# Sixteen batches of attention and a mixture of experts on one core: from stages with loops to one unrolled pipeline

## The chip, the cores and the metric

The kernel runs on one core of a Trainium2 chip. The metric is the device time of one execution in microseconds, as the median of several runs. A profile is one more execution, recorded instruction by instruction; its times are those of that execution.

## The reference

The input is `x`, 16 batches of 256 tokens of width 128, all in float32. It is normalised, passed through causal attention with 16 heads and an ALiBi slope, and through a mixture of eight experts; the two results are multiplied and added to `x`.

```python
xn = _layernorm(x, axis=-1)
q = _lora(x, Wq, Aq, Bq).reshape(B, T, H, DH).transpose(0, 2, 1, 3)
...
s = jnp.einsum('bhqd,bhkd->bhqk', q, k) / math.sqrt(DH)
s = s + alibi[None] + mask
p = jax.nn.softmax(s, axis=-1)
o = jnp.einsum('bhqk,bhkd->bhqd', p, v).transpose(0, 2, 1, 3).reshape(B, T, E)
...
for i in range(num_experts):
    mask = (indices == i).astype(x.dtype)[..., None]
    xi = x * mask
    h = jax.nn.relu(xi @ W1[i] + b1[i])
    out = out + (h @ W2[i] + b2[i])
...
g = _silu(_L0_ffn_ref(xn, ...))
x = x + s * g
```

Each token is routed to one expert by the argmax of `xn @ Wr + br`, and an expert that a token is not routed to still adds its constant, `relu(b1) @ W2 + b2`.

## The kernel before

The work is in stages. Each engine has one instruction stream, written out by hand, and they meet at semaphores.

*Projection.* `projection_steps` goes through the 16 batches, with a hardware loop over batches 4 to 7 and the rest written out. For a batch VectorE normalises two tiles of 128 tokens (`normalise`), TensorE transposes them (`turn`) and multiplies them by the query and key weights (L906) and the value and routing weights (L920). Queries and keys are split into three bf16 parts (ScalarE L528 and L535, VectorE L685, GpSimd L417), stored to HBM by SyncE (`store_parts`, L301) and, the third part, by GpSimd (L423), and loaded back as `q_stack` and `k_stack` (`load_stacks`, L309), four buffers deep. Beside the last eight batches the max pass of batches 0 and 1 runs (`early`).

*Attention.* `attention_steps` runs one step for each batch. A step has eleven units (`UNITS`), each a group of head pairs and one block of queries. The max pass computes scores in one orientation to find each row's maximum (TensorE L957 and L965, VectorE L694); the maxima are turned (`turn_max`) and stored as three more rows of `q_stack` (`load_max_rows`, L316), so that the second pass gives shifted scores (TensorE L988 and L996), which ScalarE exponentiates (L572) and TensorE multiplies by `v_diag` (`values`, L1035). Step i makes the scores of batch i and the max pass of batch i + 2, pair by pair in turns. At the end of a step ScalarE copies the sum out as `oT` (L587); the division and the output projection come in the next step. Two PSUM banks hold max scores and two hold scores: unit u waits until unit u - 2 of its kind has been read. Steps 14 and 15 have no max pass; there scores go two units ahead through four banks.

*Routing and experts.* In step 0 the slots of all tokens are worked out (`slot_of`), and in steps 0 to 3 GpSimd scatters the normalised tiles into HBM, one indirect DMA a tile, eight a step (`scatter`, L440). After step 4 (`EXPERTS_AFTER`) attention stops and 39 tiles of sorted rows go through their experts in a loop over `TURNS`: SyncE loads rows, TensorE turns them (L1124), ScalarE copies the tile's expert out of `w_all` into one of three `w_slot` (`copy_weights`, L600), TensorE makes the hidden layer (L1131), VectorE the rectifier in four operations (`relu`, L831), TensorE the output (L1140), VectorE copies it (`keep_y`, L839), and SyncE stores it. From then on GpSimd gathers expert rows, four or so a step (L446), and adds the constant row, ScalarE and VectorE make the gate, and GpSimd the residual.

Eight fixed banks of PSUM serve these uses by hand.

## Time and profile before

| what | us |
|---|---|
| median of 3 runs | 444.14 |
| lowest and highest | 444.05, 451.12 |
| the profiled execution | 448.91 |
| its span, first to last instruction | 447.1 |
| TensorE busy in it | 350.9 |
| VectorE busy in it | 241.9 |
| ScalarE busy in it | 211.3 |
| GpSimd busy in it | 159.6 |

The engines run side by side, so the busy times don't add up to the span. TensorE's busy time has its instructions' modelled ends, so a busy stretch need not be one at full rate. The mean granted TensorE clock over the span is 0.847 of full speed.

### The profile page before, as it was taken

Reading aid. Unit: us, or ns where it says so; the run is one execution under the profiler, and the core shown is the slowest. Engines: PE = TensorE matmul, PEld = TensorE weight load, DVE = VectorE, ACT = ScalarE, POOL = GpSimd, SP = SyncE. Lnnn points to the kernel's source line nnn. Section 1 sums busy time; section 2 is a strip of 40 time slices with the busy share of each in tenths; the row PEclk is TensorE's granted clock in tenths of the full one; section 3 lists DMA queues with packets and bytes.
Section 4 is the critical chain, followed back from the end, with each engine's and each line's share of the span. In section 5 each row is a group of like instructions: output and inputs, shape, how many; then the busy total and the mean of one; then the engine's idle time right before and its main releaser. Section 6 shows DMA issues by size and latency. Waiting matters only on the chain.

```text
span 447.1 us, 13302 instructions
## 1 busy us (share of the span) xinstructions
PE 350.9 (78%) x5048; PEld 231.5 (52%) x5048; DVE 241.9 (54%) x644; ACT 211.3 (47%) x416; POOL 159.6 (36%) x167
## 2 busy tenths in 40 slices
PE   6746959877538485979999998768797697898993
PEld 3324536542314242559999997343453353455662
DVE  3727467665324242638888876344564554668411
ACT  1415634352315242666666663334454354566762
POOL 2114534425543434029200001464742732625211
PEclk9765898886669586989999999666978968999998
DMA  8997875566214141512222221231212212220400
GB/s 230 176 305 219 259 225 170 147 192 195 80 58 156 62 164 53 168 36 58 70 70 66 69 65 51 84 101 28 89 46 63 95 34 69 84 75 5 149 27 24
DMA packets 55346, 48.29 MB, mean 108 GB/s; under 512 B 4600, under 2 KB 49272, under 8 KB 55296
## 3 DMA queue, kind: packets, MB, share of 16 engines
q1 hardware_dynamic: 52480, 41.29, 31.3%
q0 software_dynamic: 2816, 6.30, 4.6%
q8 instruction: 36, 0.59, 0.6%
q14 instruction: 14, 0.11, 0.1%
HBM read 25.29 MB, written 21.89 MB: 106 GB/s over the span
## 4 chain that ended last, share of the span: by engine, by line
PE 58%; DMA 9%; issue 8%; DVE 7%; SPq 6%; another core or an unknown queue 5%; ACT 5%; POOL 1%; ACTq 0%; POOLq 0%; DVEq 0%
PE bank L988 12%; PE bank L1035 11%; PE bank L1131 8%; PE bank L1140 8%; PE bank L996 6%; DMA qk_parts<-w_slots 4%; SPq L301 3%; DVE row_max L694 3%; ACT probs L572 3%; PE bank L1067 2%; SPq L309 2%; DMA k_stack<-qk_parts 2%; PE bank L965 2%; PE bank L1061 2%
## 5 line engine op out<-in xcount | busy, mean ns | idle before, releaser
L694 DVE TENSOR_REDUCE row_max<-bank 128x2 f32<-128x512 f32 (+3 forms) x176 | 110.4, 636 | 121.9 <-PE bank L965 78.2
L572 ACT ACTIVATE probs<-bank 128x512 f32<-128x512 f32 (+1 forms) x176 | 94.3, 558 | 132.5 <-PE bank L996 89.7
L988 PE MATMUL bank<-q_stack,k_stack 64*64 64x64 bf16 (+3 forms) x1024 | 85.1, 281 | 23.3 <-DVE row_max L694 11.9
L1035 PE MATMUL bank<-probs,v_diag 128*32 128x64 f32 (+3 forms) x1024 | 68.1, 353 | 33.4 <-ACT probs L572 21.5
L957 PE MATMUL bank<-k_stack,q_stack 54*64 54x64 bf16 (+3 forms) x1024 | 85.7, 283 | 10.8 <-DVE row_max L694 7.0
L988 PEld LDWEIGHTS bank<-q_stack,k_stack 64*64 64x64 bf16 x1024 | 50.6, 148 | 59.8 <-issue 32.5
L831 DVE TENSOR_SCALAR hT<-bank,w_slots 128x128 f32<-128x128 f32 x156 | 53.3, 404 | 18.5 <-PE bank L1131 18.3
L996 PE MATMUL bank<-cb 64*64 64x128 bf16 (+2 forms) x352 | 62.8, 343 | 0.0
L965 PE MATMUL bank<-cb 64*64 64x128 bf16 (+2 forms) x352 | 62.4, 348 | 0.3 <-issue 0.3
L957 PEld LDWEIGHTS bank<-k_stack,q_stack 54*64 54x64 bf16 x1024 | 49.6, 149 | 13.2 <-DVE row_max L694 8.9
L446 POOL DMA_INDIRECT xn_all<-expert_rows,slot_of x32 | 30.6, 956 | 70.2 <-DMA expert_rows<-y_slot 62.0
L1035 PEld LDWEIGHTS bank<-probs,v_diag 128*32 128x32 f32 x1024 | 21.3, 117 | 65.2 <-ACT probs L572 33.9
L600 ACT ACTIVATE w_slots<-w_all 128x1036 f32 x39 | 41.6, 1067 | 24.1 <-PE bank L1140 23.1
L1131 PE MATMUL bank<-xnT_slot,w_slots 128*128 128x128 f32 x312 | 42.7, 281 | 1.4 <-ACT w_slots L600 1.4
L1140 PE MATMUL bank<-w_slots,hT 128*128 128x128 f32 x312 | 41.5, 276 | 0.5 <-DVE hT L831 0.5
L1131 PEld LDWEIGHTS bank<-xnT_slot,w_slots 128*128 128x128 f32 x312 | 39.3, 198 | 1.7 <-issue 1.6
L1140 PEld LDWEIGHTS bank<-w_slots,hT 128*128 128x128 f32 x312 | 37.9, 192 | 0.9 <-DVE hT L831 0.7
L440 POOL DMA_INDIRECT sorted_rows<-xn_all,slot_of x32 | 31.1, 971 | 18.5 <-DVE slot_of L779 9.5
L427 POOL TENSOR_TENSOR v_diag<-v_all,cf 128x512 f32<-128x512 f32 x16 | 16.7, 1042 | 55.0 <-PE bank L1035 55.0
L417 POOL TENSOR_TENSOR w_slots<-w_slots 128x512 bf16<-128x512 f32 x16 | 18.6, 1162 | 45.3 <-ACT w_slots L535 43.5
L459 POOL TENSOR_TENSOR v_all<-v_all,xn_all 128x256 f32<-128x256 f32 x15 | 10.9, 725 | 65.1 <-DVE xn_all L807 49.3
L906 PE MATMUL bank<-xnT_slot,w_eff 128*128 128x256 f32 x64 | 31.1, 618 | 0.0
(114 smaller groups left out, 433.8 us busy)
## 6 DMA issues: line engine op xcount, KB each, us to landing
qk_parts<-w_slots SPq DMA_DIRECT2D x32, 192.0 KB, 2.7
q_stack<-qk_parts SPq DMA_DIRECT2D x32, 192.0 KB
k_stack<-qk_parts SPq DMA_DIRECT2D x32, 192.0 KB
w_all<-w_experts SPq DMA_DIRECT2D x8, 514.0 KB
qk_parts<-w_slots SPq DMA_DIRECT2D x32, 128.0 KB, 2.9
sorted_rows<-zeros SPq DMA_DIRECT2D x1, 2496.0 KB, 20.0
xn_slot<-sorted_rows SPq DMA_DIRECT2D x39, 64.0 KB, 1.8
expert_rows<-y_slot SPq DMA_DIRECT2D x39, 64.0 KB, 1.5
```

The lines of the kernel that those rows point to most:

```text
L440: pool.indirect_dma_start(xs_dram[:, :], bass.IndirectOffsetOnAxis(slot_of[:, n:n + 1], axis=0), xn_all[:, n, :], None).then_inc(S["scatte ...
L572: act.activation(probs[:, u, 0:w], score_bank(i, r, u)[:, 0:w], ACT.Exp).then_inc(S["exp_done"], 1)
L600: act.activation(w_slot[r], w_all[:, bass.ds(e, 1), :].rearrange("p o f -> p (o f)"), ACT.Copy).then_inc(S["w_done"], 1)
L694: dve.tensor_reduce(row_max[r][:, n, pairs[0]:pairs[-1] + 1], bank[first_bank + (u + r) % 2][:, 0:ln_u * len(pairs)].rearrange("p (c k) -> ...
L831: last = dve.tensor_scalar(hT[:, r, c, :], bank[r][:, c * P:(c + 1) * P], w_slot[r][:, WE + c:WE + c + 1], w_slot[r][:, WE + NC_H + c:WE + ...
L957: pe.matmul(bank[first_bank + (u + r) % 2][to, c * ln_u:(c + 1) * ln_u], q[rows, p, n::NBLK], blocks(k[rows, p, :], 0, n + 1), start=(c == ...
L965: last = pe.matmul(bank[first_bank + (u + r) % 2][to, 0:ln_u * len(pairs)].rearrange("p (c k) -> p c k", k=ln_u)[:, :, n::n + 1], ident_b[ ...
L988: pe.matmul(score_bank(b, r, u)[rows, c * ln_u:(c + 1) * ln_u], k[rows, p, kb::NBLK], blocks(q[rows, p, :], kb, NBLK), start=(c == 0), sto ...
L996: last = pe.matmul(score_bank(b, r, u)[rows, 0:ln_u * len(pairs)].rearrange("p (c k) -> p c k", k=ln_u)[:, :, 0::n + 1], ident_b[rows, row ...
L1035: last = pe.matmul(by_block[:, :, kb:NBLK], v_diag[r][:, kb, p, :], probs[:, w, c * ln_u:(c + 1) * ln_u], start=(kb == 0 and g == 0), stop ...
L1131: last = pe.matmul(bank[r][:, c * P:(c + 1) * P], w_slot[r][:, c * P:(c + 1) * P], xsT_slot[:, r, :], start=(c == 0), stop=True, skip_grou ...
L1140: last = pe.matmul(bank[3 + r][:, 0:D], hT[:, r, c, :], w_slot[r][:, HID + c * D:HID + (c + 1) * D], start=(c == 0), stop=(c == NC_H - 1))
```

## The change

The stages become one pipeline, and all loops are written out.

- Before the first step all 32 tiles are normalised (eight on VectorE, 24 on ScalarE), transposed and kept (`xnT_all`), and routed. Only batches 0 to 3 are projected. Slots are worked out and ten tiles scattered there, twelve more in step 0 and ten in step 1. The max pass of batches 0 and 1 follows the routing.
- Step i makes the scores and values of batch i, the max pass of batch i + 2, the query and key projection of batch i + 4 and the value projection of batch i + 2.
- From unit 2 of step 2 on, every second unit but unit 0 also takes one expert tile, five a step, up to step 9. Rows are loaded and turned four tiles at a time. The rectifier is one operation on VectorE, a maximum with -b1. What this leaves out, and what the experts not chosen add, is in a constant row of each expert (`CROW`), made by `constant_rows` in step 1 and `spread_rows` in step 2, copied along with the weights (1156 columns where 1036 were) and added in `keep_y`.
- From step 10 on GpSimd gathers nine tiles a step; eight chunks of four tiles are gated.
- PSUM becomes two rings and one fixed bank: four banks that VectorE empties, three that ScalarE empties, one for the values. `bank_uses` lists all uses in TensorE's order, and each use waits until the bank's last one has been emptied. Every score unit, also in steps 14 and 15, goes through the ring of three.
- SyncE stores the third part too. The 2.5 MB of zeros are issued after the parts of batches 0 and 1, where they stood ahead of them, and all eight experts are loaded in step 0.

The core of the diff, with what each engine does in a step:

```diff
-LN_GROUPS = (slice(0, NT // 4), slice(NT // 4, NT // 2), slice(NT // 2, NT))
+LN_GROUPS = (slice(0, NT // 4), slice(NT // 4, NT))
...
+PROBS = 6
...
+AHEAD = 4
+TURN_O, PROJECT, TURN_MAX, TURN_BACK, VALUES_OF, OUT = 1, 2, 4, 6, 7, 9
+FIRST_PLACE = 2 * NU + 2
+PLACES = [divmod(FIRST_PLACE + 11 * t // 5, NU) for t in range(SLOT_TILES + 1)]
+TILE_AT = {place: t for t, place in enumerate(PLACES)}
...
+CHUNK = 4
+CHUNKS = NT // CHUNK
+FIRST_GATHER = PLACES[SLOT_TILES][0] + 1
+GATHERED = {FIRST_GATHER: 9, FIRST_GATHER + 1: 18, FIRST_GATHER + 2: 27, FIRST_GATHER + 3: NT}
+GATE_AT = {divmod(FIRST_GATHER * NU + 8 + 5 * c, NU): c for c in range(CHUNKS)}
...
+SCATTERED_BEFORE, SCATTERED = 10, {0: 22, 1: NT}
...
+    for i in range(NB):
+        for u in range(NU):
+            act.append(("scores", i, u))
+            if i + 2 < NB:
+                vec.append(("max", i + 2, u))
+            if i > 0 and u == TURN_O:
+                vec.append(("o_tok", i - 1))
+            if i + AHEAD < NB and u == PROJECT:
+                vec.append(("qk", i + AHEAD))
+            if i + 1 < NB and u == TURN_MAX:
+                act.append(("nmax", i + 1))
+            if i > 0 and u == TURN_BACK:
+                act.append(("o2T", i - 1))
+            if i + 2 < NB and u == VALUES_OF:
+                act.append(("v", i + 2))
+            if i > 0 and u == OUT:
+                act.append(("s", i - 1))
...
+            if (i, u) in TURN_AT:
+                act.append(("rows", TURN_AT[i, u]))
+            if (i, u) in TILE_AT:
+                t = TILE_AT[i, u]
+                if t < SLOT_TILES:
+                    vec.append(("hidden", t))
+                if t > 0:
+                    vec.append(("y", t - 1))
+    vec.append(("o_tok", NB - 1))
+    act += [("o2T", NB - 1), ("s", NB - 1)]
+    return {key: (n % 4, n // 4) for n, key in enumerate(vec)}, {key: (n % 3, n // 3) for n, key in enumerate(act)}
...
+        vec_bank, act_bank, pv_bank = banks[0:4], banks[4:7], banks[7]
...
+        def wait_vec_full(eng, *key):
+            k, use = VEC[key]
+            eng.wait_ge(vec_full[k], use + 1)
+            return vec_bank[k], vec_empty[k]
...
+            for b in (0, 1):
+                for part in range(3):
+                    store_part(b, part)
             sp.wait_ge(S["zero_src"], 1)
             sp.dma_start(xs_dram.rearrange("(p r) d -> p r d", p=P),
                          zeros[:, :].unsqueeze(1).to_broadcast([P, SLOT_TILES, D])).then_inc(S["zeros_out"], 16)
             load_stacks(0)
+            for part in range(3):
+                store_part(2, part)
             load_stacks(1)
+            for part in range(3):
+                store_part(3, part)
             load_stacks(2)
+            load_stacks(3)
+            load_max_rows(0)
...
+            for i in range(NB):
+                for u in range(NU):
+                    if u == 0 and STACKS <= i + 3 < NB:
+                        load_stacks(i + 3)
+                    if i == 0 and u in (2, 3):
+                        for e in range(4):
+                            load_expert(4 * (u - 2) + e)
+                    if u == TURN_MAX + 1 and i + 1 < NB:
+                        load_max_rows(i + 1)
+                    if u == TURN_MAX + 2 and i + AHEAD < NB:
+                        for part in range(3):
+                            store_part(i + AHEAD, part)
+                    if (i, u) == (2, 0):
+                        load_rows(0)
+                        load_rows(1)
+                    if (i, u) in ROWS_AT:
+                        load_rows(ROWS_AT[i, u])
+                    if TILE_AT.get((i, u), 0) > 0:
+                        store_y(TILE_AT[i, u] - 1)
...
             for i in range(NB):
+                if i + 1 < NB:
+                    spread_v(i + 1)
+                if i + AHEAD < NB:
+                    third_part(i + AHEAD)
+                if i in SCATTERED:
+                    scatter(SCATTERED.get(i - 1, SCATTERED_BEFORE), SCATTERED[i])
+                if i == FIRST_GATHER:
                     for r in range(3):
+                        pool.wait_ge(S[f"y_out{r}"], 16 * (SLOT_TILES // 3))
+                for c in range(CHUNKS - 1):
+                    if ADDED_IN[c] == i:
+                        add_x(c, slice(CHUNK * c, CHUNK * (c + 1)))
+                if i in GATHERED:
+                    gather(GATHERED.get(i - 1, 0), GATHERED[i])
...
+            def normalise(n):
+                act.wait_ge(S["nmr_done"], 2)
+                act.activation(xn_all[:, n, :], x_all[:, n, :], ACT.Identity, bias=nmr[:, n:n + 1], scale=rstd[:, n:n + 1]).then_inc(S["xn_act"], 1)
...
+            def copy_weights(t):
+                e = act.value_load(tile_expert[0:1, t:t + 1], min_val=0, max_val=E - 1)
+                if t >= 3:
+                    wait_vec_emptied(act, "y", t - 3)
+                act.activation(w_slot[t % 3], w_all[:, bass.ds(e, 1), :].rearrange("p o f -> p (o f)"), ACT.Copy).then_inc(S["w_done"], 1)
...
+            for i in range(NB):
                 for u in range(NU):
                     n, pairs, ln_u = lens(u)
+                    w, g = ln_u * len(pairs), i * NU + u
+                    if g >= PROBS:
+                        act.wait_ge(S["pv_ps"], (g - PROBS) // NU * NPV + PV_OF[(g - PROBS) % NU] + 1)
+                    bank, emptied = wait_act_full(act, "scores", i, u)
+                    act.activation(probs[:, g % PROBS, 0:w], bank[:, 0:w], ACT.Exp).then_inc(emptied, 1)
+                    if i + AHEAD < NB:
+                        if u == PROJECT:
+                            first_part(i + AHEAD)
+                        if u == PROJECT + 3:
+                            second_part(i + AHEAD)
+                    if i + 1 < NB and u == TURN_MAX:
+                        max_rows(i + 1)
+                    if i > 0 and u == TURN_BACK:
+                        out_o2T(i - 1)
+                    if i + 2 < NB and u == VALUES_OF:
+                        keep_v(i + 2)
+                    if i > 0 and u == OUT:
+                        out_s(i - 1)
+                    if (i, u) == (2, 1):
+                        act.wait_ge(S["tile_expert_done"], 1)
+                        act.wait_ge(S["b1_done"], 1)
+                        act.wait_ge(S["experts_in"], 16 * E)
+                        for h in range(2):
+                            wait_vec_emptied(act, "crow", h)
+                        copy_weights(0)
+                    if (i, u) in TURN_AT:
+                        turn_rows(TURN_AT[i, u])
+                    if TILE_AT.get((i, u), SLOT_TILES) + 1 < SLOT_TILES:
+                        copy_weights(TILE_AT[i, u] + 1)
+                    if (i, u) in GATE_AT:
+                        gate_tanh(GATE_AT[i, u])
...
+            def relu(t):
+                k, use = VEC["hidden", t]
+                dve.wait_ge(vec_full[k], use + 1)
+                dve.wait_ge(S["w_done"], t + 1)
+                dve.tensor_tensor(hT[:, t % 2], vec_bank[k][:, :].rearrange("p (c k) -> p c k", c=NC_H),
+                                  w_slot[t % 3][:, NB1:CROW].unsqueeze(2).to_broadcast([P, NC_H, P]), ALU.max).then_inc(vec_empty[k], 1)
+            def keep_y(t):
+                bank, emptied = wait_vec_full(dve, "y", t)
+                wait(dve, f"y_out{t % 3}", 16 * (t // 3))
+                dve.tensor_tensor(y_slot[:, t % 3, :], bank[:, 0:D], w_slot[t % 3][:, CROW:WB], ALU.add).then_inc(emptied, 1)
...
+            def begin_vec(*key):
+                k, use = VEC[key]
+                if use > 0:
+                    pe.wait_ge(vec_empty[k], use)
+                return vec_bank[k], vec_full[k]
...
+            def constant_rows():
+                pe.wait_ge(S["experts_in"], 16 * E)
+                pe.wait_ge(S["b1_cols_done"], NC_H)
+                bank, full = begin_vec("crow")
+                for e in range(E):
+                    for c in range(NC_H):
+                        pe.matmul(bank[0:E, 0:D], b1_cols[:, e, c, :], w_all[:, e, W2 + c * D:W2 + (c + 1) * D], start=(e == 0 and c == 0), stop=False)
+                pe.matmul(bank[0:E, 0:D], ones_f[0:E, 0:E], b2_sb, start=False, stop=True).then_inc(full, 1)
...
+            turn(0)
+            pe.wait_ge(S["w_eff_done"], 1)
+            project(0)
+            project(1)
+            project_v(0)
+            project_v(1)
+            turn(1)
+            project(2)
+            project(3)
+            route(0)
+            route(1)
+            for g in range(2, NB // 2):
+                turn(g)
+                if g > 2:
+                    route(g - 1)
+            route(NB // 2 - 1)
+            count_in_tiles()
+            count_before()
+            pe.wait_ge(S["const_rows_in"], 16 * 4)
+            for u in range(NU):
+                max_scores(0, u)
+            for u in range(NU):
+                max_scores(1, u)
+                if u == 2:
+                    turn_max(0)
...
+                    if i > 0 and u == TURN_O:
+                        turn_o(i - 1)
+                    if i + AHEAD < NB and u == PROJECT:
+                        project(i + AHEAD)
+                    if i + 1 < NB and u == TURN_MAX:
+                        turn_max(i + 1)
+                    if i > 0 and u == TURN_BACK:
+                        turn_o_back(i - 1)
+                    if i + 2 < NB and u == VALUES_OF:
+                        project_v(i + 2)
+                    if i > 0 and u == OUT:
+                        out_project(i - 1)
+                    if (i, u) == CROW_AT:
+                        constant_rows()
+                    if (i, u) == CROW_SPREAD_AT:
+                        spread_rows(0)
+                        spread_rows(1)
+                    if (i, u) in TURN_AT:
+                        turn_rows(TURN_AT[i, u])
+                    if (i, u) in TILE_AT:
+                        t = TILE_AT[i, u]
+                        if t < SLOT_TILES:
+                            hidden(t)
+                        if t > 0:
+                            output(t - 1)
```

## Rows read from the trace of the kernel before

**Rows 1.** The page, part 1: busy time and share of the span of each engine.

```profile
PE 350.9 (78%) x5048; PEld 231.5 (52%) x5048; DVE 241.9 (54%) x644; ACT 211.3 (47%) x416; POOL 159.6 (36%) x167
```

**Rows 2.** One source line, L587: the copies that end the attention steps.

```profile
L587 ACT ACTIVATE oT<-bank x16: 597/597/597, 117.9 to 438.7; 128x512 f32<-128x512 f32 x16
```

**Rows 3.** Windows between those copies, core 0: stretch, its length, busy time by engine.

```profile
0.00:92.20 92.20, 67.56 (x532) 39.38 (x532) 51.97 (x167) 36.77 (x87) 33.31 (x41) 0.81 0.79 219
...
117.90:183.60 65.70, 42.03 (x754) 22.52 (x754) 23.38 (x51) 22.63 (x45) 26.24 (x27) 0.73 0.33 111
183.60:195.10 11.50, 10.77 (x250) 6.41 (x250) 7.77 (x19) 7.43 (x17) 1.03 (x1) 1.00 0.28 91
195.10:275.10 80.00, 77.25 (x667) 76.20 (x667) 60.91 (x195) 49.93 (x81) 17.41 (x7) 0.98 0.21 61
...
295.60:395.10 99.50, 76.91 (x1488) 42.54 (x1484) 54.18 (x108) 47.85 (x96) 48.96 (x57) 0.84 0.21 66
395.10:418.80 23.70, 21.73 (x502) 13.08 (x504) 17.63 (x39) 15.63 (x34) 7.66 (x9) 1.00 0.23 72
418.80:429.90 11.10, 11.10 (x178) 6.97 (x178) 1.93 (x4) 7.91 (x16) 2.49 (x3) 1.00 0.29 87
429.90:438.70 8.80, 8.70 (x148) 5.55 (x148) 0.78 (x2) 6.82 (x16) 1.45 (x2) 1.00 0.06 17
438.70:447.10 8.40, 1.81 (x10) 1.14 (x10) 1.63 (x4) 0.95 (x2) 1.44 (x2) 0.75 0.10 32
```

**Rows 4.** Windows of GpSimd's scatters alone (L440): steps 1 to 3, step 4.

```profile
117.90:183.60 65.70, 23.14 (x24) 0.73 0.33 111
183.60:195.10 11.50, 0.00 (x0) 1.00 0.28 91
```

**Rows 5.** Windows of GpSimd's gathers alone (L446): steps 6 to 11, steps 12 and 13.

```profile
295.60:395.10 99.50, 22.98 (x25) 0.84 0.21 66
395.10:418.80 23.70, 0.00 (x0) 1.00 0.23 72
```

**Rows 6.** Timeline, 108 to 118 us: start, duration, engine, line, idle before and releaser.

```profile
113.09 0.95 POOL L440 DMA_INDIRECT sorted_rows<-xn_all,slot_of  x1 [0.30 <-issue]
114.08 0.28 PE L957 MATMUL bank<-k_stack,q_stack 54*64 54x64 bf16 x2 [1.14 <-issue]
...
115.66 0.69 DVE L694 TENSOR_REDUCE row_max<-bank 128x4 f32<-128x512 f32 x1 [5.22 <-remote]
```

**Rows 7.** Groups by line: busy time, mean ns of one, idle time before and releasers.

```profile
L572 ACT ACTIVATE probs<-bank 128x512 f32<-128x512 f32 (+1 forms) x176 | 94.3, 558 | 132.5 <-PE bank L996 89.7 <-remote 42.5
...
L600 ACT ACTIVATE w_slots<-w_all 128x1036 f32 x39 | 41.6, 1067 | 24.1 <-PE bank L1140 23.1 <-issue 1.0
...
L685 DVE TENSOR_TENSOR w_slots<-bank,w_slots 128x512 f32<-128x512 f32 x16 | 11.0, 688 | 27.6 <-ACT w_slots L528 27.6
...
L594 ACT ACTIVATE xnT_slot<-bank 128x128 f32<-128x128 f32 x39 | 10.6, 271 | 1.9 <-PE bank L1124 1.9
...
L638 DVE BATCH_NORM_STATS2 stats<-x_all 128x6 f32<-128x128 f32 x32 | 6.6, 278 | 5.0 <-DMA x_all<-x 5.0
```

**Rows 8.** Timeline, 102 to 104 us, VectorE: one operation of the routing.

```profile
102.58 0.43 DVE L777 TENSOR_TENSOR hT<-hT,onehot_b 128x256 f32<-128x256 f32 x1
```

**Rows 9.** DMA issues: size in KB and median us from issue to landing.

```profile
sorted_rows<-zeros SPq DMA_DIRECT2D x1, 2496.0 KB, 20.0
```

**Rows 10.** Timeline, 73.5 to 76.2 us, TensorE: one batch's projection.

```profile
73.80 1.91 PE L906 MATMUL bank<-xnT_slot,w_eff 128*128 128x256 f32 x4
75.64 0.70 PE L920 MATMUL bank<-w_v,xnT_slot 128*64 128x72 f32 x16
```

**Rows 11.** Chain, 203 to 208 us: one expert tile in the loop.

```profile
203.35 0.11 PE bank L1124
203.46 0.89 PE bank L1140 x8
204.35 0.89 PE bank L1131 x8
```

1094 lines of the change are left out of this document (462 added, 632 removed).

## Prediction

> **What bounds the kernel now.** I read the page for the engines' shares, then cut the span at the sixteen copies that end an attention step, and asked for the chain and the timeline in the stretches that stood out. No engine is full over the whole span: TensorE 78%, VectorE 54%, ScalarE 47% [rows 1]. The steps end at the copies of `oT` [rows 2], and between these cuts the stretches differ [rows 3]. The first 92.2 us load, normalise and project all sixteen batches before the first step. Step 4 takes 11.5 us and steps 12 and 13 23.7 us together; steps 1 to 3 take 65.7 us, and steps 6 to 11 99.5 us. The expert stage is 80.0 us with TensorE busy for 77.25.
>
> What sets the slow steps apart is GpSimd's indirect transfers: 24 scatters in the 65.7 us, none in step 4 [rows 4], 25 gathers in the 99.5 us, none in steps 12 and 13 [rows 5]. The loss is (65.7 - 3 x 11.5) / 24 = 1.30 us for a scatter and (99.5 - 6 x 11.5) / 25 = 1.22 us for a gather. One transfer holds GpSimd for 0.95 us and 0.30 us of issue, so the loss is about the length of the burst. Inside a burst TensorE emits two to four matmuls and then idles 1.14 us with nothing visible to wait for, and VectorE waits 5.22 us for its next scores [rows 6]. In such stretches the granted clock averages 0.73 and 0.84, in undisturbed steps 1.00 [rows 3].
>
> **The opening.** Before the first step the new kernel normalises all tiles, transposes and routes them, projects only batches 0 to 3, and makes the max pass of batches 0 and 1. VectorE needs 32 x 0.278 us of statistics [rows 7] after x has come; with the rest of its work the second group's scales are ready at about 23 us. ScalarE then has 24 x 0.271 us of normalising (nearest row: its copy of one tile), and ten 512-wide copies of 0.60 us, six for the transposes and four for the parts [rows 2, 7]: 13 us with hand-overs, to some 36.5. Routing is some eight VectorE operations of about 0.43 us [rows 8], ten tiny ones and three hand-overs between engines, together 10 us: slots at 46.5. VectorE takes them in its order before the 22 maxima, 22 x 0.69 = 15 us [rows 6], so the first scores could stand at 62. Ten scatters start at 46.5 as well. With TensorE halted they push the max passes back by 10 x 1.27 = 12.7 us less what four PSUM banks buffer; I take 11 and get 73 us. Below stands 62 (the bursts hidden), above 82: SyncE now puts the 2.5 MB of zeros, 20.0 us to landing [rows 9], ahead of the first stack loads, and behind these are queued the parts of batches 2 and 3, two more loads and the first max rows.
>
> **Projection inside the steps.** Twelve batches project in steps 0 to 11. The two 256-wide products take 1.84 us until the value products begin, and these 0.70 us with the last one's drain [rows 10]: 2.3 us of TensorE a step, plus three copies on ScalarE (1.6 us) and one subtraction of 0.69 us on VectorE [rows 7]. A step had 11.5 us. The last step, without max pass and with scores two units ahead, takes 8.8 us, which I take as TensorE's work alone, so up to 2.7 us of the 11.5 are gaps. Bounds for a step with projection: 11.5 (hidden) to 13.8; I take 13.2, since the gaps lie between short units and the products are one block. The third part's store leaves GpSimd's queue (16 issues) for SyncE's; SyncE then waits there for GpSimd, and behind it stand the expert stores and the next stack loads. Their price is nothing while a step lasts longer than issue and landing, and it rises only if GpSimd is late.
>
> **Expert tiles inside steps 2 to 9.** A tile is 0.89 + 0.89 + 0.11 = 1.90 us of TensorE [rows 11]; 39 in eight steps make 9.3 us a step. TensorE's own work is then 8.8 + 2.3 + 9.3 = 20.4 us. ScalarE has 7.43 us (step 4 [rows 3]) + 1.6 + 4.9 weight copies of 1.067 x 1156/1036 = 1.19 us + 0.75 for rows = 15.6. VectorE has 7.77 + 0.69 + 4.9 x (0.69 for one 512-wide maximum + 0.28 for a 128-wide sum, as the statistics [rows 7]) = 13.2. TensorE stays last. Bounds: 20.4 with every gap filled, 11.5 + 2.3 + 9.3 = 23.1 with none. I take 21.8: tiles stand in units 2, 4, 6, 8 and 10, where the value products wait for an exponential too, so that a tile covers the wait behind it and not the one just before. Eight steps: 174.4 (163 to 185).
>
> **Added and removed.** The rows of constants are 66 matmul records at 0.89/8 = 0.111 us, 7.4 us in step 1, and four of 512 columns in step 2, 1.8 us; before, two matmuls and work on GpSimd beside the experts did this. The first rows come from HBM only in step 2 behind four stack loads on SyncE, so TensorE waits some 3 us at unit 1 (0 to 6). Together 12.2 us, none hidden. The loops vanish at no gain, as the chain runs through them without a gap [rows 11]. The waits of the two PSUM rings replace the old ones. TensorE's queue holds everything behind a full bank, but four and three banks leave two units of slack, where two banks left one: nothing, or -0.2 us a step, which is inside the bounds above.
>
> **Indirect transfers.** The count is the same, 32 and 32: ten scatters in the opening, twelve from the middle of step 0, ten from the middle of step 1, nine gathers a step from step 10. At 1.27 us those in the steps cost 54 x 1.27 = 68.6 us. Bounds: 0.6 (if the denser bursts fall on waits for the gates, which need the same gathers) to 1.5 us, that is 32 to 81.
>
> **The sum**, in the profiled execution: opening 73; steps 0 and 1 2 x 13.2; steps 2 to 9 174.4; steps 10 and 11 2 x 13.2; steps 12 and 13 2 x 11.5; steps 14 and 15 20.5 (were 19.9, now without the longer look-ahead); end 8.4 as now [rows 3]; constants and first rows 12.2; transfers 68.6. Total 432.9 against 447.1. With the 1.8 us around the span, 434.7 against 448.91. The median of the runs is 444.14, so 444.14 x 434.7 / 448.91 = 430 us.
>
> **Rivals.**
> *The weight copies get in the way of the exponentials (slower).* On ScalarE's queue a copy of 1.19 us now stands between two exponentials, with a read of the tile's expert before it. In its favour: exponentials already wait 89.7 us for TensorE and TensorE's value products for them [rows 7], a tight ring. Against it: after a unit's scores ScalarE needs 0.60 + 1.19 and some 0.3 us of hand-overs, 2.1, while TensorE has values and tile, 2.3, to do. It decides when the copy and its read last 0.2 us longer than I think; each tile would then cost the copy, 39 x 1.19 = 46 us: 476 us.
> *The transfers cost half.* If TensorE's halt is not tied to the number of transfers, the 64 cost 0.63 us each, and 40 us go: 390 us. For it: with four banks a halted TensorE can catch up on work waiting for it. Against it: 1.30 and 1.22 us held for bursts of eight and of four. The Trainium skill speaks for this rival: SBUF — State Buffer, "Who interferes with whom", says that only VectorE and GpSimd share ports and that "PE and ACT never wait on anyone". The trace does not bear it out as it stands: TensorE idles 1.14 us at a time in the bursts [rows 6] and in no step without them. By that rule alone the halts would need another cause that the change might remove.
> *Nothing is hidden (no change).* Expert steps of 23.1 (+10 us), projection at 13.8 (+2), zeros ahead of the stacks (+9): 451 us. For it: the zeros take 20.0 us to land [rows 9], and merged work shares rings in strict order. Against it: 2.7 us of gaps a step.
>
> **How the numbers follow.** Forecast 0.50, its own range 415 to 440; half cost 0.18; nothing hidden 0.20; copies in the way 0.12. A measurement of this kernel tells 2% from no change, here 435.3 and 453. Faster: 0.40 of the forecast and the 0.18, 0.58. Same: 0.10 and 0.17 of the third, 0.27. Slower: 0.12 and 0.03, 0.15. The range reaches from the upper part of the half-cost case to just past the third, 396 to 456, which leaves out about 2 in 10.
>
> **What would show it.** The first exponential near 73 us; steps 2 to 9 at 20.4 to 23.1 us with the granted clock at 1.00 and TensorE's share above 90%; steps 0, 1 and 10 to 13 with halts as long as GpSimd's bursts; SyncE not waited for outside unit 1 of step 2. The forecast is wrong if exponentials in steps 2 to 9 start late with a weight copy just before them, if the first scores wait for `q_stack` or `k_stack`, or if a halt per transfer is far from 1.27 us.

## Result: slower by 4.6%, and the profile after

The kernel after takes 468.91 us (median of 10 runs, 467.01 to 469.71), the kernel before 449.14 us (median of 10, 444.05 to 451.12). The ratio is 1.046, with a 95% interval of 1.042 to 1.050. The forecast of 430 us lies on the other side of the kernel before, and the measured time lies outside the range of 396 to 456 us. The profiled execution after took 468.46 us, its span 466.3 us. Some executions of this kernel are disturbed, and ratios and verdicts use the undisturbed ones alone.

The page, part 1, of the kernel after, which answers to [rows 1]:

```profile
PE 382.6 (82%) x5178; PEld 259.5 (56%) x5178; DVE 212.3 (46%) x483; ACT 218.0 (47%) x381; POOL 110.5 (24%) x113
```

TensorE counts as busy for 32 us more than before, though the change adds only the products of the constant rows, some 10 us. Part of the rest is products that last longer than before, as will be seen.

The windows of the kernel after, cut at the same sixteen copies of `oT` (now L625), answer to [rows 3]. The first is the opening up to the first exponential, which starts at 70.89 us; then step 0, step 1, step 2, step 3, step 4, steps 5 to 9, steps 10 to 13, step 14, step 15 and the end. Behind a stretch and its length stand busy time and instructions (x) of TensorE, of its weight loads, of VectorE, ScalarE and GpSimd, then the granted clock, the DMA share and GB/s.

```profile
0.00:70.90 70.90, 53.11 (x373) 40.63 (x377) 35.51 (x116) 22.40 (x49) 19.18 (x25) 0.66 0.68 197
70.90:98.80 27.90, 16.14 (x250) 8.55 (x247) 10.54 (x27) 7.59 (x16) 12.74 (x13) 0.72 0.52 190
98.80:133.90 35.10, 27.58 (x340) 16.59 (x340) 8.77 (x19) 9.09 (x18) 11.85 (x12) 0.78 0.33 98
133.90:161.10 27.20, 26.62 (x358) 18.47 (x362) 15.16 (x30) 17.18 (x27) 2.19 (x2) 0.94 0.19 54
161.10:186.30 25.20, 23.59 (x358) 17.56 (x358) 13.34 (x28) 15.65 (x24) 2.20 (x2) 1.00 0.30 89
186.30:212.00 25.70, 24.09 (x362) 18.02 (x366) 13.34 (x28) 16.21 (x25) 2.20 (x2) 1.00 0.33 98
212.00:339.10 127.10, 119.03 (x1765) 88.77 (x1769) 65.99 (x139) 76.03 (x119) 11.00 (x10) 0.99 0.29 86
339.10:434.30 95.20, 68.36 (x1074) 36.70 (x1072) 42.92 (x84) 38.26 (x76) 44.37 (x43) 0.78 0.28 81
434.30:445.90 11.60, 11.21 (x166) 6.70 (x168) 3.99 (x7) 7.53 (x15) 3.60 (x3) 1.00 0.09 26
445.90:457.50 11.60, 11.10 (x160) 6.33 (x160) 0.78 (x2) 7.08 (x15) 0.45 (x1) 1.00 0.09 24
457.50:466.30 8.80, 1.80 (x10) 1.14 (x10) 1.97 (x5) 0.95 (x2) 0.72 (x1) 0.76 0.10 30
```

The first exponential, from the timeline of ScalarE:

```profile
70.89 1.57 ACT L595 ACTIVATE probs<-bank 128x512 f32<-128x512 f32 x3 [3.45 <-PE bank L1006]
```

Against the terms of the sum:

| stretch | forecast, us | measured, us | difference |
|---|---|---|---|
| opening | 73 | 70.9 | -2.1 |
| steps 0 and 1 (projection, constant rows, 22 scatters) | 61.7 | 63.0 | +1.3 |
| steps 2 to 9 (expert tiles) | 179.2 | 205.2 | +26.0 |
| steps 10 to 13 (32 gathers) | 90.0 | 95.2 | +5.2 |
| steps 14 and 15 | 20.5 | 23.2 | +2.7 |
| end | 8.4 | 8.8 | +0.4 |

The expert steps are the miss. Steps 3 to 9 last 178.0 / 7 = 25.4 us each, outside even my bounds of 20.4 and 23.1, at a granted clock of 0.99 to 1.00: nothing was throttled. Three things can be read in them.

The waits of TensorE in the kernel after: line, releaser, total, how many, the longest.

```profile
PE bank L998 <- DVE rem L674: 11.3, 7, 1.6
```

In seven steps a score product waits 1.6 us for VectorE's `remainder`, the subtraction that empties the projection's bank. The timeline of step 4 shows the place:

```profile
192.03 0.69 DVE L812 TENSOR_TENSOR hT<-bank,w_slots 128x512 f32<-128x512 f32 x1 [2.38 <-PE bank L1098]
192.93 0.29 DVE L818 TENSOR_TENSOR y_slot<-bank,w_slots 128x128 f32<-128x128 f32 x1 [0.20 <-PE bank L1106]
...
193.45 0.69 DVE L702 TENSOR_REDUCE row_max<-bank 128x2 f32<-128x512 f32 x1 [0.23 <-PE bank L986]
...
194.16 0.68 DVE L674 TENSOR_TENSOR rem<-bank,parts 128x512 f32<-128x512 f32 x1
194.99 0.33 PE L998 MATMUL bank<-q_stack,k_stack 64*64 64x192 bf16 x2 [1.61 <-DVE rem L674]
```

The max pass of unit 4 takes the fourth bank after the projection's, which is the same bank. VectorE empties it in program order only in unit 3, behind the tile's rectifier, the tile's sum and the maximum of unit 3.

Second, the value products of the kernel after in step 15 (each row covers two units), and the exponentials beside the second row:

```profile
447.66 0.64 PE L1049 MATMUL bank<-probs,v_diag 128*32 128x256 f32 x8
449.03 1.12 PE L1049 MATMUL bank<-probs,v_diag 128*32 128x256 f32 x8
450.88 0.91 PE L1049 MATMUL bank<-probs,v_diag 128*32 128x192 f32 x8
453.01 0.79 PE L1049 MATMUL bank<-probs,v_diag 128*32 128x192 f32 x8
...
448.87 0.98 ACT L595 ACTIVATE probs<-bank 128x512 f32<-128x512 f32 x2 [0.45 <-PE bank L1006]
```

Eight products of one shape last 0.64 us or 1.12 us. The long groups begin with only the first of their two exponentials done and stand for the second: the one at 449.03 us begins 0.16 us after its second exponential, which lasts 0.60 us. No idle time is listed there, so this wait counts as busy time. That is where part of the 32 us comes from.

Third, ScalarE is not late. The weight copies last what I expected, and almost no time is idle ahead of them:

```profile
L586 ACT ACTIVATE w_slots<-w_all 128x1156 f32 x39 | 45.5, 1167 | 4.9 <-issue 3.0
```

### The profile page after: what moved, and what is told of

It is laid out like the page before. It is cut to its first block, busy times and chain, and to the rows that moved or that the text cites. A ratio compares the mean times of both kernels' runs of the same rounds, so it can differ in the third digit from the quotient of the medians.

```text
span 466.3 us, 12674 instructions
## 1 busy us (share of the span) xinstructions
PE 382.6 (82%) x5178; PEld 259.5 (56%) x5178; DVE 212.3 (46%) x483; ACT 218.0 (47%) x381; POOL 110.5 (24%) x113
## 4 chain that ended last, share of the span: by engine, by line
PE 74%; issue 9%; DVE 6%; another core or an unknown queue 5%; ACT 3%; DMA 1%; SPq 1%; DVEq 0%; ACTq 0%
PE bank L998 13%; PE bank L1049 12%; PE bank L1098 8%; PE bank L1106 8%; PE bank L928 6%; PE bank L1006 5%; PE bank L1082 3%; PE bank L942 3%; PE bank L1068 2%; PE bank L978 2%; PE bank L935 2%; ACT probs L595 2%; PE bank L1118 2%; PE bank L919 1%
## 5 line engine op out<-in xcount | busy, mean ns | idle before, releaser
L1049 PE MATMUL bank<-probs,v_diag 128*32 128x64 f32 (+3 forms) x1024 | 76.7, 327 | 19.0 <-issue 15.3
L986 PE MATMUL bank<-cb 64*64 64x128 bf16 (+2 forms) x352 | 59.5, 334 | 0.3 <-issue 0.3
L1006 PE MATMUL bank<-cb 64*64 64x128 bf16 (+2 forms) x352 | 57.1, 318 | 2.4 <-issue 2.4
L438 POOL TENSOR_TENSOR parts<-rem,parts 128x512 bf16<-128x512 f32 x16 | 18.5, 1158 | 165.2 <-ACT parts L522 165.2
L812 DVE TENSOR_TENSOR hT<-bank,w_slots 128x512 f32<-128x512 f32 x39 | 27.0, 692 | 54.1 <-PE bank L1098 54.1
L586 ACT ACTIVATE w_slots<-w_all 128x1156 f32 x39 | 45.5, 1167 | 4.9 <-issue 3.0
L445 POOL TENSOR_TENSOR v_diag<-v_ring,cf 128x512 f32<-128x512 f32 x16 | 17.2, 1073 | 126.4 <-PE bank L1049 126.4
L1098 PE MATMUL bank<-xsT_slot,w_slots 128*128 128x128 f32 x312 | 43.9, 285 | 0.0
L1098 PEld LDWEIGHTS bank<-xsT_slot,w_slots 128*128 128x128 f32 x312 | 39.2, 195 | 7.2 <-issue 7.2
L928 PE MATMUL bank<-xnT_all,w_eff 128*128 128x256 f32 x64 | 31.6, 633 | 1.8 <-ACT xnT_all L510 1.8
L533 ACT ACTIVATE nmaxT<-bank 24x512 bf16<-24x512 f32 x16 | 9.4, 587 | 32.1 <-PE bank L1059 29.6
```

Of the source, the lines that this page charges most:

```text
L586: act.activation(w_slot[t % 3], w_all[:, bass.ds(e, 1), :].rearrange("p o f -> p (o f)"), ACT.Copy).then_inc(S["w_done"], 1)
L928: last = pe.matmul(bank[:, n * T:(n + 1) * T], w_eff[:, n, :], by_block, start=(n == 0), stop=True, skip_group_check=True)
L986: last = pe.matmul(bank[to, 0:ln_u * len(pairs)].rearrange("p (c k) -> p c k", k=ln_u)[:, :, n::n + 1], ident_b[rows, rows], mask_qk[rows] ...
L1006: last = pe.matmul(bank[rows, 0:ln_u * len(pairs)].rearrange("p (c k) -> p c k", k=ln_u)[:, :, 0::n + 1], ident_b[rows, rows], mask_kq[row ...
L1049: last = pe.matmul(by_block[:, :, kb:NBLK], v_diag[b % 2][:, kb, p, :], probs[:, (b * NU + w) % PROBS, c * ln_u:(c + 1) * ln_u], start=(kb ...
L1098: last = pe.matmul(bank[:, c * P:(c + 1) * P], w_slot[t % 3][:, c * P:(c + 1) * P], xsT_slot[:, t // 4 % 2, t % 4, :], start=(c == 0), sto ...
```

## Experiments

Eleven kernels change the kernel after, four the kernel before, where the text says so. Steps are cut at the copies of `oT` throughout.

**1. The late bank.** On VectorE, `remainder` moves to the end of unit 2.

```diff
-                    if u == PROJECT + 1 and i + AHEAD < NB:
-                        remainder(i + AHEAD)
...
                         if t > 0:
                             keep_y(t - 1)
+                    if u == PROJECT and i + AHEAD < NB:
+                        remainder(i + AHEAD)
```

> VectorE empties the projection's bank one unit earlier (remainder at the end of unit 2, behind that unit's tile, instead of in unit 3). Theory 'late bank': the wait of 1.6 us that TensorE shows in each of steps 2 to 9 ahead of a score product, released by remainder, goes; steps 2 to 9 fall from 25.6 to about 24.0, total 469 to 456. Theory 'full TensorE' (the products add up to the step, the wait only collects slack that another bank would show): steps stay at 25.0 or more, total 465 or more. Theory 'weight copies': no change, 468 to 469.

Measured: 463.8 us (463.28 to 464.91, ratio 1.032, 1.025 to 1.039). Windows of steps 3 to 9:

```profile
163.70:332.90 169.20, 165.08 (x2477) 122.82 (x2481) 91.99 (x195) 107.90 (x168) 15.40 (x14) 1.00 0.31 92
```

A step falls from 25.4 to 24.2 us, so the late bank cost 1.2 us a step. TensorE now counts as busy for 165.08 of 169.20 us. The rest of the miss is in what counts as busy. The total of 456 was not reached, since the stretches with transfers (steps 0 and 1, and 10 to 13) came out 4 us longer.

**2. Short weight copies.** From the fourth tile on only the 132 columns of biases and constant rows are copied.

```diff
-                act.activation(w_slot[t % 3], w_all[:, bass.ds(e, 1), :]...
+                c0 = 0 if t < 3 else NB1
+                act.activation(w_slot[t % 3][:, c0:WB], w_all[:, bass.ds(e, 1), c0:WB]...
```

> From the fourth tile on, ScalarE copies only the 132 columns of biases and constant rows into the tile's slot (not the 1024 of weights, so the experts' products use the wrong expert's weights): a copy falls from 1.17 to about 0.25 us. Theory 'weight copies in the way of the exponentials' (the rival of the prediction): 36 x 0.9 us go, total about 436. Theories 'full TensorE' and 'late bank': 466 to 469, steps 2 to 9 within 0.4 us of 25.6.

Measured: 468.25 us (465.15 to 469.38). The group of the copies (379 ns in the mean), and the windows of steps 3 and 4, which are as they were:

```profile
L587 ACT ACTIVATE w_slots<-w_all 128x132 f32 (+1 forms) x39 | 14.8, 379 | 5.5 <-issue 3.8
```

```profile
161.90:187.10 25.20, 23.59 (x358) 17.56 (x358) 13.34 (x28) 11.34 (x24) 2.20 (x2) 1.00 0.30 89
187.10:212.80 25.70, 24.09 (x362) 18.01 (x366) 13.34 (x28) 11.94 (x25) 2.20 (x2) 1.00 0.34 98
```

ScalarE loses 4.3 us of work a step and the step loses none. The rival "copies in the way" is out.

**3. A quarter of each tile's products.**

```diff
-                for c in range(NC_H):
+                for c in range(1):
                     last = pe.matmul(bank[:, c * P:(c + 1) * P], w_slot[t % 3]...
```

and the same in `output`.

> Each expert tile runs one of its four hidden products and one of its four output products (the experts' output is incomplete), so 6 x 0.22 = 1.33 us of TensorE less for each of 39 tiles; all copies, waits and VectorE's work stay. Theory 'full TensorE': steps 2 to 9 lose 4.9 x 1.33 = 6.5 us each, 25.6 to 19.1, total about 417. Theory 'weight copies' or any other engine as the bound: they lose less than 2 us. The step of the prediction, 2.7 us of gaps that work fills: 13.2 us of step and 0.6 us for each tile, 16.1 or less.

Measured: 426.42 us (one run). Steps 3 to 9:

```profile
157.10:299.50 142.40, 124.25 (x2055) 78.79 (x2048) 87.88 (x195) 102.48 (x168) 15.04 (x14) 0.98 0.37 109
```

A step falls from 25.4 to 20.3 us. The 34 tiles of these steps lose 35.6 us, 1.05 of the 1.33 us of products taken out of each. So about four fifths of a product's time is paid. My forecast would have a step of 16.1 us here; none came near.

**4 and 5. More work for TensorE in the kernel before.** This is the step of my sum by itself: how much of an attention step of 11.5 us is gap? Fifteen fp32 products into a free bank are added to each step, in five blocks of three (experiment 4) or in one block (experiment 5).

```diff
+                        if u >= 6:
+                            for c in range(3):
+                                pe.matmul(bank[6][:, c * P:(c + 1) * P], wp_sb[:, :], ident_f, ...)
```

> The kernel before, with 15 more fp32 products of 128 columns on TensorE in each of steps 1 to 15 (three at each of units 6 to 10, into a bank that is free there, read by nobody): 15 x 0.22 = 3.3 us. The prediction's step, 2.7 us of a step of 11.5 are gaps: step 4 and steps 12 and 13 grow by 0.6 us to 12.1. Theory 'full TensorE', no gaps in these steps: they grow by 3.3 us to 14.8. Step 15, without a max pass, grows by 3.3 us in both.

> The kernel before with the same 15 products a step as in the fourth experiment, but in one block at unit 8 in place of five blocks of three. Theory 'a change of kind has a price': step 4 grows by 3.4 us in place of 3.9, so a block's two changes cost 0.1 to 0.15 us; step 15 grows by 3.8 in place of 4.4. Theory 'no price': both grow as with five blocks. A gap of 2.7 us that work fills at any place: 0.6 us.

Measured, one run each: 500.40 and 502.06 us. Windows of step 4 and step 15, experiment 4:

```profile
196.20:211.50 15.30, 14.78 (x281) 10.05 (x277) 7.86 (x19) 7.41 (x15) 1.03 (x1) 1.00 0.19 67
477.80:490.90 13.10, 13.06 (x178) 8.96 (x178) 0.78 (x2) 6.76 (x14) 1.46 (x3) 1.00 0.04 13
```

and experiment 5:

```profile
193.60:208.60 15.00, 14.33 (x280) 9.84 (x280) 7.77 (x19) 7.38 (x16) 1.04 (x1) 1.00 0.21 70
479.50:491.90 12.40, 12.36 (x178) 8.84 (x177) 0.78 (x2) 6.75 (x14) 1.46 (x2) 1.00 0.05 13
```

Step 4 grows by 3.8 and 3.5 us, step 15 by 4.3 and 3.6 us [rows 3]. Step 4 hides 0.5 us of the five blocks and 0.1 us of the one block. Steps 12 and 13 together grow from 23.7 to 32.1 and 30.7 us, 4.2 and 3.5 us each, and hide 0.1 us of either. Of the 2.7 us of gaps in my sum at most 0.5 us is there. Five blocks cost more than one: (3.8 - 3.5) / 4 = 0.08 to (4.3 - 3.6) / 4 = 0.18 us for each further block of fp32 products between bf16 scores.

**6. Plain transfers.** The 32 scatters and 32 gathers become plain transfers of 128 rows from the same queue of GpSimd, in the kernel after (first) and in the kernel before (second).

```diff
-                    pool.indirect_dma_start(y_tok[:, n, :], None, y_dram[:, :],
-                                            bass.IndirectOffsetOnAxis(slot_of[:, n:n + 1], axis=0))...
+                    pool.dma_start(y_tok[:, n, :], y_dram[n * P:(n + 1) * P, :])...
```

> The changed kernel with its 32 scatters and 32 gathers as plain transfers of the same 128 rows from the same queue of GpSimd at the same places (rows then go to and come from the wrong slots). Theory 'the address list costs' (the halts of TensorE belong to indirect transfers): steps 0, 1 and 10 to 13 lose 54 x 1.27 = 69 us, total near 400. Theory 'the queue costs' (any transfer that GpSimd issues halts TensorE): total 460 to 469 and the idle stretches of 4 to 7 us stay. Theory 'halts follow the time GpSimd holds the burst': the loss shrinks in the ratio of the issue time of a plain transfer to the 1.27 us of an indirect one.

> The kernel before with its 32 scatters and 32 gathers as plain transfers of the same rows from the same queue (rows go to and come from the wrong slots). The prediction's price, 1.27 us less what a plain transfer costs (about 0.4 by the changed kernel's last four steps with plain transfers): 64 x 0.85 = 54 us less, total near 392, and the changed kernel stays about as much slower without indirect transfers as with them (409 against 392). If instead the change made the transfers dearer, the kernel before gains clearly less than the changed one's 59 us: 405 or more.

Measured: 409.0 us for the kernel after (406.76 to 411.25), 377.38 us for the kernel before (376.73 to 378.03, ratio 0.851, 0.847 to 0.855). Windows of the kernel before with plain transfers, steps 1 to 3 and 6 to 11, against [rows 3]:

```profile
110.00:145.10 35.10, 32.63 (x754) 19.66 (x754) 22.78 (x51) 22.13 (x45) 15.83 (x27) 1.00 0.63 215
253.80:324.20 70.40, 65.91 (x1504) 39.24 (x1508) 52.01 (x108) 47.40 (x97) 38.08 (x56) 1.00 0.31 95
```

Every step from 1 to 13, but for the one with the expert stage, takes 11.4 to 12.2 us, as step 4 and steps 12 and 13 did before [rows 3]. The halts belong to indirect transfers, and to nothing else in these steps: (447.1 - 376.4) / 64 = 1.10 us each over the whole kernel, (65.7 - 35.1) / 24 = 1.28 us for a scatter and (99.5 - 70.4) / 25 = 1.16 us for a gather. My 1.27 us was right for the bursts of before; the 0.4 us that I took for a plain transfer was not, so that the total came out at 377 in place of 392. The Trainium skill's sentence in SBUF — State Buffer, "Who interferes with whom", that "PE and ACT never wait on anyone", speaks of the ports of SBUF. Read as wide as its words, it agrees with the steps with plain transfers (11.4 to 12.2 us) and not with those with indirect ones (21.9 and 16.6 us in the mean); no run here shows whether a port is the cause.

The kernel after gains less, 466.3 - 407.8 = 58.5 us, because its last steps have a wait of their own. Without halts steps 10 to 13 still take 70.3 us:

```profile
338.14 0.63 ACT L572 ACTIVATE w_slots<-xn_all 128x512 f32<-128x512 f32 x1 [4.18 <-DMA xn_all<-expert_rows]
338.68 1.07 ACT L593 ACTIVATE probs<-bank 128x512 f32<-128x512 f32 x2
```

The gate's tanh stands on ScalarE's queue for its gather, and the exponentials stand behind it. Apart from indirect transfers the change costs not 19 but 407.8 - 376.4 = 31 us. Some 14 of these lie in steps 10 to 13, which take 56.6 us when no transfers stand in them (experiment 8).

**7. Values two units behind.** With the early remainder, every unit's value products come two units after its scores; those of the last two units, the copy of `oT` and the turn of o come in the next step.

```diff
-TURN_O, PROJECT, TURN_MAX, TURN_BACK, VALUES_OF, OUT = 1, 2, 4, 6, 7, 9
+TURN_O, PROJECT, TURN_MAX, TURN_BACK, VALUES_OF, OUT = 3, 3, 4, 7, 8, 10
...
-                    if u - 1 in PV_AFTER:
-                        values(i, u - 1)
+                    if i > 0 and u < 2:
+                        values(i - 1, NU - 2 + u)
+                    if u - 2 in PV_AFTER:
+                        values(i, u - 2)
```

A first form moved only the last unit's products (and the division to `TURN_O`):

> The early remainder of the first experiment, and the last unit's value products one unit later, behind the next step's first scores, with the copy of oT, the turn of o and the division behind them (turn of o in unit 2). Theory 'full TensorE with one wait left per step' (the 0.83 us for which the last value products wait for their exponential): steps 2 to 9 fall from 24.3 to about 23.5, and all 15 boundaries together give 10 us or somewhat more in the steps at the end, where no max pass covers the wait: total about 452. Theory 'the ring moves the wait': another bank is late, 462 to 465.

Measured: 465.6 us (464.33 to 466.82, ratio 1.052), no gain over experiment 1 (ratio 1.032): most expert steps took 24.7 us in place of 24.2, and steps 14 and 15 stayed at 11.8 and 11.5 us. The wait listed as idle was not the one that counted. Then all of them:

> The early remainder, and every unit's value products two units behind its scores instead of one (the last two units' stand in the next step; turn of o and projection in unit 3). In the traces so far a run of value products lasts 1.07 to 1.12 us where the same run lasts 0.64 us in the kernel before: it starts when the first of its two exponentials is done and stands for the second, which no idle row shows. Theory 'hidden waits': steps 14 and 15 fall from 11.6 to about 9 us each, steps 2 to 9 from 24.3 to 23.5, total about 451. Theory 'full TensorE': 462 to 465, steps 14 and 15 at 11.5.

Measured: 451.02 us (450.43 to 451.52, ratio 1.017, 1.014 to 1.021). The value products of step 15, its last copy, and the first two exponentials of step 14:

```profile
430.64 0.64 PE L1054 MATMUL bank<-probs,v_diag 128*32 128x256 f32 x8
432.59 0.64 PE L1054 MATMUL bank<-probs,v_diag 128*32 128x256 f32 x8
...
417.96 1.17 ACT L601 ACTIVATE probs<-bank 128x512 f32<-128x512 f32 x2
...
438.84 0.60 ACT L592 ACTIVATE oT<-bank 128x512 f32<-128x512 f32 x1 [0.23 <-PE bank L1054]
```

and the windows of step 4 and of steps 14 and 15 together:

```profile
181.50:205.60 24.10, 24.10 (x370) 17.55 (x358) 14.29 (x29) 16.10 (x27) 2.21 (x3) 1.00 0.36 104
419.00:438.80 19.80, 19.51 (x312) 11.68 (x306) 3.27 (x7) 13.23 (x28) 3.44 (x3) 1.00 0.10 29
```

The long groups are gone, and most expert steps take 23.7 us. The 19.8 us of steps 14 and 15 are not the like of 11.1 + 8.8 in the kernel before [rows 3], since a copy of `oT` now stands behind the first two units of the next step: the window has 312 records, there it had 326. From the start of step 14's first exponential to the last copy it is 438.84 - 417.96 = 20.9 us here, 452.94 - 430.30 = 22.6 in experiment 1 and 438.67 - 419.28 = 19.4 in the kernel before. The hidden wait cost 0.5 us in an expert step, where tiles cover it, and 0.9 us in each of the last two.

**8. Dense tiles.** With the early remainder, one tile in every unit, so that the 39 tiles stand in steps 2 to 5.

```diff
-PLACES = [divmod(FIRST_PLACE + 11 * t // 5, NU) for t in range(SLOT_TILES + 1)]
+PLACES = [divmod(FIRST_PLACE + t, NU) for t in range(SLOT_TILES + 1)]
```

> The early remainder, and one expert tile in every unit from unit 2 of step 2 (three and a half steps) in place of five in every step (eight steps); gathers then start in step 6. Theory 'full TensorE': a tile costs its products wherever it stands, total 464 within 4 us; a step with 11 tiles lasts about 14.5 + 11 x 2 = 36.5 us. Theory 'tiles fill gaps of a step' (the prediction): fewer steps have tiles, 4.5 steps get their 2.7 us of gaps back, total 474 or more.

Measured: 473.9 us (472.38 to 474.58), 10 us more than experiment 1, the total that the gap theory names. Windows of steps 2 to 5, of steps 10 and 11 (projection, no tiles, no transfers) and of steps 12 and 13 (neither):

```profile
135.00:279.50 144.50, 138.91 (x1753) 110.07 (x1756) 74.89 (x153) 88.29 (x122) 8.81 (x8) 0.98 0.25 74
383.80:413.70 29.90, 28.50 (x544) 15.81 (x548) 17.82 (x38) 18.05 (x36) 5.64 (x5) 1.00 0.38 116
413.70:440.40 26.70, 24.41 (x534) 14.26 (x536) 17.11 (x37) 16.05 (x32) 3.31 (x3) 1.00 0.15 47
```

This run has what no other has, the changed step by itself: 14.95 us with projection, where I had 13.2 and bounds of 11.5 and 13.8, and 13.35 us without, where I had 11.5. A tile costs (144.5 - 4 x 14.95) / 39 = 2.17 us here and (27.5 + 169.2 - 8 x 14.95) / 39 = 1.98 us in experiment 1 (its step 2 took 27.5 us). At five tiles a step a tile covers 0.2 us of waits, about 1 us a step; but with at most 0.5 us of gaps in an old step (experiments 4 and 5) these are mostly the waits of the changed step itself. They make 39 x 0.19 = 7.4 of the 12 us by which steps 2 to 13 are longer than in experiment 1; the rest lies in the steps with gathers.

What TensorE waits for in steps 12 and 13 of this run:

```profile
PE bank L1059 <- DVE nmax L723: 1.3, 2, 0.9
PE bank L1049 <- ACT probs L595: 0.8, 2, 0.4
PE bank L998 <- DVE row_max L702: 0.2, 1, 0.2
```

A changed step without projection is 1.85 us longer than the old one, and these waits, first of all the one for the turn of the maxima, make 1.15 us of it. With projection a step is only 1.6 us longer still, for 2.3 us of products.

**9. Spread gathers.** With the early remainder, one gather at the end of each unit of steps 10 to 12, in place of bursts of nine.

```diff
+                    for u in range(NU):
+                        n = (i - FIRST_GATHER) * NU + u
+                        wait_act_emptied(pool, "scores", i, u)
+                        if n < NT:
+                            gather(n, n + 1)
```

> The early remainder, and the 32 gathers one at each unit's end over three steps (10 to 12) in place of bursts of nine in four steps. Theory 'a burst outlasts what the rings hold': single transfers are covered by the work that stands in four and three banks, steps 10 to 13 fall from 96.9 to about 70, total near 440. Theory 'each transfer costs its 1.27 us': steps 10 to 13 stay within 4 us of 96.9, total 460 to 467, and the idle stretches of 4 to 7 us become many short ones.

Measured: 452.6 us (451.61 to 453.24), neither theory's number. My edit had also moved the residual's sums behind the gathers, and SyncE's queue shows it:

```profile
397.01 2.49 POOL L464 TENSOR_TENSOR xn_all<-xn_all,x_all 128x512 f32<-128x512 f32 x2 [1.34 <-ACT probs L601]
...
398.31 1.61 SPq L387 DMA_DIRECT2D out<-xn_all  x2
...
399.96 1.56 SPq L346 DMA_DIRECT2D q_stack<-nmaxT  x2
```

The store waits for the sum, and the max rows for the next step's first scores stand behind the store. With the sums put back:

> As the run with spread gathers, but GpSimd's sums of the residual stand ahead of a step's gathers again (there they had been moved behind, and SyncE's stores, which wait for them, stood ahead of the max rows that the next step's first scores need). Theory 'those two idle stretches of 4.4 and 4.8 us are that queue': total near 443, steps 10 to 13 near 77. Theory 'they belong to the transfers': 450 to 453.

Measured: 447.22 us (ratio 0.998, 0.994 to 1.002). Steps 10 to 13:

```profile
333.70:413.00 79.30, 63.15 (x1076) 34.19 (x1074) 43.37 (x85) 37.21 (x77) 44.80 (x43) 0.89 0.34 97
```

79.3 us against 96.9 in experiment 1 (332.9 to 429.8 us): a burst's gather costs 0.55 us more than a lone one.

**10. The mends together.** Experiments 1, 7 and 9 in one kernel, and then the 22 scatters of steps 0 and 1 spread as well.

> Early remainder, value products two units behind and spread gathers together. If the three causes are separate, their gains add: 469 - 5 - 13 - 20 = 431, faster than the kernel before. If values two units behind already cover the gathers' halts, or the gathers' halts swallow what the values gain: 440 or more.

> As the run with the three together, and the 22 scatters of steps 0 and 1 spread over their units too. Theory 'a burst outlasts the rings': steps 0 and 1 lose about 22 x 0.6 = 13 us, total about 13 below that run. Theory 'each transfer costs its 1.27 us': no difference within 3 us.

Measured: 438.08 us (ratio 0.978, 0.971 to 0.985) and 428.8 us (426.11 to 431.77, ratio 0.957, 0.947 to 0.966). The first had been expected at 431. The 13 us in that sum for experiment 7 came from two series of runs, and the kernel before took 449.5 us beside experiment 1 and 443.7 us beside experiment 7; beside each other, the runs of 447.22 and 438.08 us give the same mend 9.1 us. By the ratios the gains add: 1.046 less 0.014, 0.015 and 0.034 is 0.983. The scatters give 9 us of the 13 expected. With these mends and the spread scatters the change is 4% faster than the kernel before. But is it the change that is faster?

**11. The kernel before with spread transfers.** Each scatter and gather of a step waits for one of that step's exponentials; nothing else changes.

```diff
-                for n in tiles:
+                for k, n in enumerate(tiles):
+                    pool.wait_ge(S["exp_done"], i * NU + k * NU // len(tiles) + 1)
```

> The kernel before with the scatters and gathers of a step spread over its units (eight scatters and three to four gathers a step, each behind an exponential). Theory 'a burst outlasts the rings': a gain here too, from 444 to about 430. Theory 'two banks of scores cannot cover even one transfer': 440 to 448, so that only the changed kernel's rings gain from the spread.

Measured: 419.75 us (418.42 to 421.73, ratio 0.938, 0.931 to 0.945), the fastest kernel of this study whose transfers use the slots. Steps 1 to 3 and 6 to 11, which take 65.7 and 99.5 us in [rows 3]:

```profile
116.50:168.60 52.10, 38.25 (x754) 22.06 (x758) 23.27 (x51) 22.00 (x45) 26.29 (x27) 0.91 0.42 141
279.90:365.10 85.20, 70.95 (x1484) 40.40 (x1488) 51.90 (x108) 47.59 (x97) 49.06 (x57) 0.94 0.25 77
```

A scatter now costs (52.1 - 35.1) / 24 = 0.71 us and a gather (85.2 - 70.4) / 25 = 0.59 us. Two banks of scores cover a lone transfer as well as the changed kernel's rings do, where a lone gather costs (79.3 - 56.6) / 32 = 0.71 us (experiments 8 and 9). With its two waits mended and 54 transfers spread, the changed kernel is still 9 us behind. But ten scatters of its opening stand in a burst, which no run spread; at 1.28 - 0.71 us each they would be worth some 6 us, an estimate. So these runs show no gain of the mended rearrangement, and not that all of the 9 us is its loss.

## Why the prediction was wrong

*The step that failed.* "The last step, without max pass and with scores two units ahead, takes 8.8 us, which I take as TensorE's work alone, so up to 2.7 us of the 11.5 are gaps." The step without max pass has less work, and two units of its scores stand in step 14, which looks ahead (148 records against 178 [rows 3]); the difference is mostly work, not gap. Experiments 4 and 5 find at most 0.5 us of gaps. My own row said so: in step 4 TensorE is busy for 10.77 of 11.50 us [rows 3], and I didn't set it against the estimate. Everything that the change moves under cover of attention was therefore paid nearly in full: the expert steps, forecast at 21.8 us, take 23.7 us even with the change's own waits mended.

*The bounds.* "20.4 with every gap filled" and "23.1 with none" left out waits that the change makes. I priced the two rings at "nothing, or -0.2 us a step". They cost 1.2 us a step by the late bank (experiment 1), and value products one unit behind their scores cost 0.5 us (experiment 7). A ring hands out banks in program order, so a bank's return depends on everything that its last reader has queued ahead, and four banks of slack were used up by one tile. Steps 14 and 15, where the change drops the look-ahead, lost 3.3 us where I had 0.6; values two units behind give back 1.7.

*Projection.* Forecast 13.2 us for a step with it, measured 14.95 us (experiment 8). That waits hide part of its 2.3 us of products held, since it adds 1.6 us to a step; what was too low is the step under it, 11.5 us in my sum and 13.35 us measured, mostly for waits that the change makes (experiment 8).

*Constant rows.* Forecast 7.4 us for the 64 products and their last two, and 3 us of waiting for the first rows. In the chain of the kernel after they stand as

```profile
124.74 8.45 PE bank L1118 x64
```

and the last two take 0.32 us more, 1.4 us above the forecast. The wait for the first rows did not come: in step 2 TensorE is busy for 26.62 of 27.20 us, and its one listed wait there is 0.5 us for VectorE.

*Indirect transfers.* 1.27 us each was right for bursts (1.28 and 1.16 us by experiment 6). In the kernel after steps 10 to 13 lose (95.2 - 29.9 - 26.7) / 32 = 1.21 us for each gather, some of it the tanh of experiment 6. That the price is the transfer's own was not right: spread out, it is 0.6 to 0.7 us. The rival "transfers cost half" had the size of a spread transfer, but both kernels issue bursts.

*The opening.* Forecast 73, measured 70.9 us, within its bounds of 62 and 82. The zeros ahead of the stack loads held nothing up: from 40 us to the first score at 70.04 us no listed wait of TensorE is for a load.

*Rivals.* "Weight copies in the way", my only mechanism for a slower kernel, is refuted by experiment 2. "Nothing hidden" was the right mechanism at 451 us; its expert step of 23.1 us and the 1.7 us of waits that the rings brought make 24.8 of the 25.4 us measured.

*Left open.* Why TensorE's and VectorE's work stalls while GpSimd issues indirect transfers is not settled: the runs tie it to indirect transfers and to the burst, not to a mechanism. The plain transfers also move rows that lie together and hold GpSimd for less time, so the address list by itself is not shown to be the cause. A part of the price may be the lower clock: in steps 1 to 3 the granted clock averages 0.73 with bursts [rows 3], 0.91 spread and 1.00 with plain transfers, and TensorE counts as busy for 42.03, 38.25 and 32.63 us; no run parts the clock from the halts. How small the spread price can get was not tried beyond one transfer a unit.

## What to carry to other kernels

Before moving work under another engine's cover, read that engine's busy time in the very stretch that is to cover it, and add a dummy block of the work there: one run tells the gap, and a comparison with a lighter stretch does not. When a buffer ring is served in program order, walk its order once on each reader's queue and look for the reader that returns a bank last. And look at what disturbs all stages before rearranging any of them: a wait ahead of each indirect transfer gained more here than the whole rearrangement with all its mends.

## What the runs showed of the hardware

Indirect transfers issued back to back by GpSimd cost the other engines 1.1 to 1.3 us each; the same number of bytes in plain transfers of rows that lie together, from the same queue, cost them nothing that the steps show (11.4 to 12.2 us with and without). Issued one at a time, an indirect transfer costs 0.6 to 0.7 us. I had expected the price to go with the count.

A group of products that waits in its middle for a second exponential lists no idle time: its duration grows, from 0.64 to 1.12 us. A busy share near 100% is not by itself proof that an engine is full. Compare the duration of one shape between stretches.

Fifteen fp32 products among bf16 score products cost TensorE 0.08 to 0.18 us more for each further block into which they were cut (experiments 4 and 5, one run each). That the change of type is the reason is not shown.
